# Second attention of a two-layer transformer block: maxima kept in PSUM, the reciprocal one step later, GpSimd's normalisation last in its step, Newton steps for eight batches

## The edit

VectorE writes the maxima into columns 128 to 255 of a PSUM bank instead of SBUF. The reciprocal of batch b moves from the end of step b+3 to step b+4, behind the split. GpSimd's normalisation goes to the end of its step, behind the residual additions, gathers and spread. TensorE's output1 goes ahead of sums1. The statistics run up to eight batches further ahead in a ring of eight rows, so that one chain of 16 instructions serves eight batches instead of four; to get that far ahead, steps 0 to 5 gather and add two or three batches. VectorE's loop is unrolled.

```diff
+NEWTON_ROWS = 2 * RING
+STATS_AHEAD = 2 * RING
...
+def residual_batches(i):
+    if i == 0:
+        return [LEAD]
+    return [b for b in ([2 * i + 4, 2 * i + 5] if i < 5 else [i + STATS_AHEAD + 1]) if b < B]
+
+
+def gather_batches(i):
+    first = {0: [5, 6, 7], 1: [8, 9], 2: [10, 11], 3: [12, 13], 4: [14, 15], 5: [16, 17]}
+    return first[i] if i in first else [b for b in [i + 12] if b < B]
...
-        head_max = sb("head_max", [P, 2, HALF])
...
@@ -482,18 +494,22 @@
                                    ALU.mult).then_inc(s1_norm_p, 1)
 
             def step_c(i, u):
+                if i < 2:
+                    if i == 1:
+                        spread1(0, 0)
+                    for b in gather_batches(i):
+                        gather(b)
+                    for b in residual_batches(i):
+                        add_experts(b)
+                else:
+                    for b in residual_batches(i):
+                        add_experts(b)
+                    for b in gather_batches(i):
+                        gather(b)
+                    if i <= B:
+                        spread1(i - 1, (u - 1) % RING)
                 if 4 <= i <= B + 3:
                     normalise_heads(i - 4, u)
-                if 1 <= i <= B:
-                    spread1(i - 1, (u - 1) % RING)
-
-                if i < RING:
-                    gather(LEAD + 2 * i)
-                    gather(LEAD + 2 * i + 1)
-                if i + LEAD < B:
-                    add_experts(i + LEAD)
-                if RING <= i and i + LEAD + RING < B:
-                    gather(LEAD + RING + i)
...
                 if not known(i) or 5 <= i <= B + 4:
                     copy_oT(i - 5, (u - 5) % RING)
-                if not known(i) or i + LEAD < B:
-                    weigh_experts(i + LEAD, (u + LEAD) % RING)
+                if not known(i):
+                    weigh_experts(i + STATS_AHEAD + 1, (u + STATS_AHEAD + 1) % RING)
+                else:
+                    for b in residual_batches(i):
+                        weigh_experts(b, b % RING)
                 for half in range(2):
                     if not known(i) or 2 <= i <= B + 1:
                         exponent1(i - 2, (u - 2) % RING, half)
 
-            pipelined(act, step_c, B, 7, LEAD)
+            pipelined(act, step_c, B, 7, STATS_AHEAD + 1)
...
+                if values_now:
+                    output1(i - 5, (u - 5) % RING)
                 if sums_now:
                     sums1(i - 3, (u - 3) % RING)
-                if values_now:
-                    output1(i - 5, (u - 5) % RING)
...
+            group_end = {FIRST - 1: (0, FIRST), RING - 1: (FIRST, RING), 2 * RING - 1: (RING, 2 * RING)}
+            for first in range(NEWTON_ROWS, B, NEWTON_ROWS):
+                group_end[first + NEWTON_ROWS - 1] = (first, first + NEWTON_ROWS)
+            newton_done = {b: NEWTON_SEM * (n + 1) for n, (first, end) in enumerate(group_end.values()) for b in range(first, end)}
+
+            def rstd_steps(last):
+                first, seen = group_end[last]
+                base = newton_done[last] - NEWTON_SEM
+                now = slice(first % NEWTON_ROWS, last % NEWTON_ROWS + 1)
...
             def normalise1(b, u):
-                if known(b) and b < FIRST:
-                    dve.wait_ge(s1_newton, NEWTON_SEM)
-                else:
-                    dve.wait_ge(s1_newton, NEWTON_SEM // RING * (b - u) + 2 * NEWTON_SEM)
+                dve.wait_ge(s1_newton, newton_done[b])
...
+            head_max = ps_nat[:, 1, P:2 * P].rearrange("p (a q) -> p a q", a=2)
...
             def split_max(b, u):
-                both = head_max[:].rearrange("p a q -> p (a q)")
+                both = ps_nat[:, 1, P:2 * P]
...
             def step_c(i, u):
-                sums_now = not known(i) or 3 <= i <= B + 2
                 if not known(i) or 2 <= i <= B + 1:
                     max_heads(i - 2, 0)
                     max_heads(i - 2, 1)
                     split_max(i - 2, (u - 2) % RING)
-                if sums_now:
+                if 4 <= i <= B + 3:
+                    invert_sums(i - 4, u)
+                if 3 <= i <= B + 2:
                     half_sums(i - 3, (u - 3) % RING)
-                if not known(i) or 4 <= i <= B + 3:
+                if 4 <= i <= B + 3:
                     normalise_heads(i - 4, u)
                 if not known(i) or FIRST <= i < B:
                     normalise1(i, u)
-                if not known(i) or 6 <= i <= B + 5:
-                    add_output1(i - 6, (u - 6) % RING)
-                if not known(i) or i + RING < B:
-                    residual_stats(i + RING, u)
-                    if u == RING - 1:
-                        rstd_steps(NEWTON_SEM // RING * (i + 1) + NEWTON_SEM, slice(0, RING), i + 1 + RING)
-                if sums_now:
-                    invert_sums(i - 3, (u - 3) % RING)
...
+            for b in range(LEAD):
+                first_residual(b)
+                residual_stats(b)
+                if b in group_end:
+                    rstd_steps(b)
+                if b == FIRST - 1:
+                    for n in range(FIRST):
+                        normalise1(n, n)
+
+            for i in range(B + 7):
+                step_c(i, i % RING)
```

More of the change, by code:

```diff
@@ L121, in xattn_ffn_kernel @@
         stats = sb("stats", [P, B, 6])
-        stats_ring = sb("stats_ring", [P, RING, 6])
+        stats_ring = sb("stats_ring", [P, NEWTON_ROWS, 6])
         mean_var = sb("mean_var", [P, B, 2])
@@ L1344, in first_residual, with residual_stats @@
                                              ALU.mult, ALU.add).then_inc(s1_first, 1)
-            def residual_stats(b, u):
+            def residual_stats(b):
                 if known(b) and b < LEAD:
@@ L1350, in residual_stats @@
                     dve.wait_ge(s1_resid, 2 * (b - LEAD) + 2)
-                wait_past(dve, s1_xn, b - RING + 1)
-                dve.bn_stats(stats_ring[:, u, :],
+                wait_past(dve, s1_xn, b - NEWTON_ROWS + 1)
+                dve.bn_stats(stats_ring[:, b % NEWTON_ROWS, :],
                              x_res[:, bass.ds(b, 1), :].rearrange("p a d -> p (a d)")).then_inc(s1_stats, 1)
-            def rstd_steps(base, now, seen):
+            group_end = {FIRST - 1: (0, FIRST), RING - 1: (FIRST, RING), 2 * RING - 1: (RING, 2 * RING)}
[6 more added lines that the diff above has]
+                now = slice(first % NEWTON_ROWS, last % NEWTON_ROWS + 1)
                 mean, off, v, r = mean_var[:, now, 0], nt[:, now], veps[:, now], rstd[:, now]
@@ L1386, in normalise1 @@
             def normalise1(b, u):
-                if known(b) and b < FIRST:
-                    dve.wait_ge(s1_newton, NEWTON_SEM)
-                else:
-                    dve.wait_ge(s1_newton, NEWTON_SEM // RING * (b - u) + 2 * NEWTON_SEM)
+                dve.wait_ge(s1_newton, newton_done[b])
+                row = b % NEWTON_ROWS
                 wait_past(dve, s1_xt_ps, b - RING + 1)
                 x_b = x_res[:, bass.ds(b, 1), :].rearrange("p a d -> p (a d)")
-                dve.tensor_scalar(xn[:, u, :], x_b, mean_var[:, u, 0:1], rstd[:, u:u + 1], ALU.subtract, ALU.mult).then_inc(s1_xn, 1)
+                dve.tensor_scalar(xn[:, u, :], x_b, mean_var[:, row, 0:1], rstd[:, row:row + 1], ALU.subtract, ALU.mult).then_inc(s1_xn, 1)
             def half_sums(b, u):
@@ L1443, in step_c @@
                     normalise1(i, u)
-                if not known(i) or 6 <= i <= B + 5:
-                    add_output1(i - 6, (u - 6) % RING)
-                if not known(i) or i + RING < B:
-                    residual_stats(i + RING, u)
-                    if u == RING - 1:
-                        rstd_steps(NEWTON_SEM // RING * (i + 1) + NEWTON_SEM, slice(0, RING), i + 1 + RING)
-                if sums_now:
-                    invert_sums(i - 3, (u - 3) % RING)
[L1453 to L1463, removed]
+                for b in residual_batches(i - 1) if i >= 1 else ():
+                    residual_stats(b)
+                if not known(i) or 5 <= i <= B + 4:
+                    add_output1(i - 5, (u - 5) % RING)
+                for b in residual_batches(i - 1) if i >= 1 else ():
+                    if b in group_end:
+                        rstd_steps(b)
+            for b in range(LEAD):
+                first_residual(b)
+                residual_stats(b)
+                if b in group_end:
+                    rstd_steps(b)
+                if b == FIRST - 1:
[3 more added lines that the diff above has]
+                step_c(i, i % RING)
             dve.wait_ge(s1_add, 2 * B)
```

## The computation

```python
x = x + _L0_ffn_ref(_layernorm(x), ...)          # mixture of experts, top 2 of 8
x = x + _L1_xattn_ref(_layernorm(x), ctx_1024, ctx_1024, mask, Wq, Wk, Wv, Wo)

def _L1_xattn_ref(qi, ki, vi, mask, Wq, Wk, Wv, Wo):     # 16 heads of 8
    ...
    scores = jnp.einsum('bhqd,bhkd->bhqk', q, k) / math.sqrt(DK)
    attn = jax.nn.softmax(scores, axis=1)
    x = jnp.einsum('bhqk,bhkd->bhqd', attn, v)
    ...
    return out
```

## The kernel as it stood

| | |
|---|---|
| time before, median of 3 (lowest to highest) | 1077.09 us (1075.41 to 1078.72) |
| the profiled execution: its time, its span | 1073.15 us, 1071.4 us |
| TensorE, VectorE, ScalarE, GpSimd busy, share of the span | 83%, 75%, 47%, 42% |
| maxima (L1407), 64 instructions | first starts at 602.7 us, last at 916.1 us |
| from 740 to 780 us: TensorE, VectorE, ScalarE, GpSimd busy | 32.69, 34.27, 13.70, 31.61 us |
| granted TensorE clock there | 0.96 |
| GpSimd's normalisation (L481), mean of one | 2946 ns |
| VectorE's maxima (L1407), mean of one | 1213 ns, two a step |
| two of TensorE's first shifts of a step (L974), starting 749.32 and 760.17 us | idle before, 3.78 and 1.04 us, until shift_lo L1417 |

### One profiled run, no edit

One profiled execution on the slowest core, in us unless ns is written; L12 is line 12 of the kernel. 1 busy time (PEld: TensorE's weight loads), 2 busy tenths in 40 slices (PEclk: granted clock), 3 DMA queues, 4 the chain that ended last, 5 costly groups with the idle time before them and its releaser, 6 DMA issues.

```text
span 1071.4 us, 23400 instructions
## 1 busy us (share of the span) xinstructions
PE 894.6 (83%) x7015; PEld 613.6 (57%) x7016; DVE 806.5 (75%) x1751; ACT 505.1 (47%) x1401; POOL 451.0 (42%) x408
## 2 busy tenths in 40 slices
PE   3999999996956999999995577887978888657776
PEld 2677777774633666666663355655655556435554
DVE  4799999997566576454544579888888787789996
ACT  3777777774326444444442233333333323155553
POOL 2221121120002632323222778878877634455564
PEclk9999999999785999999998689999999999979997
DMA  3000000070200111111111100000000000000000
GB/s 126 10 12 10 7 10 10 7 280 2 79 1 13 38 42 43 40 43 39 44 37 44 45 25 19 23 15 22 20 17 18 5 5 1 1 1 20 20 18 22
DMA packets 36513, 33.03 MB, mean 31 GB/s; under 512 B 6557, under 2 KB 33181, under 8 KB 36213
## 3 DMA queue, kind: packets, MB, share of 16 engines
q1 hardware_dynamic: 32117, 23.57, 6.8%
q0 software_dynamic: 4352, 8.92, 3.0%
HBM read 23.56 MB, written 8.91 MB: 30 GB/s over the span
## 4 chain that ended last, share of the span: by engine, by line
PE 60%; DVE 28%; issue 6%; ACT 2%; POOL 1%; DMA 1%; DVEq 1%; ACTq 0%; POOLq 0%
PE ps_tr L889 12%; DVE head_max L1407 6%; PE ps_out L904 6%; PE ps_tr L764 6%; PE ps_tr L974 5%; PE ps_nat L775 4%; PE ps_nat L999 4%; PE ps_tr L958 3%; PE ps_out L785 3%; PE ps_nat L897 3%; PE ps_tr L768 3%; DVE shift_hi L1415 3%; DVE blk_scale L1484 2%; DVE probs L1496 2%; DVE probs L1474 1%
## 5 line engine op out<-in xcount | busy, mean ns | idle before, releaser
L560 ACT ACTIVATE probs<-ps_tr,neg_max 128x128 f32<-128x128 f32 x512 | 139.8, 389 | 57.3 <-DVE neg_max L1142 43.3
L442 POOL DMA_INDIRECT xg<-tok_z,slot_tok x72 | 70.4, 977 | 211.7 <-PE ps_in L880 134.4
L889 PE MATMUL ps_tr<-gate_up,xgT 128*128 x288 | 137.6, 601 | 2.1 <-ACT xgT L612 2.1
L481 POOL TENSOR_TENSOR gate_up<-gate_up,head_sum 128x1280 f32<-128x1280 f32 x32 | 94.3, 2946 | 81.2 <-DVE head_sum L1403 81.1
L414 POOL TENSOR_TENSOR slotted<-kT,slot_mask 128x512 f32<-128x512 f32 x32 | 33.3, 1042 | 194.5 <-ACT kT L547 194.5
L1318 DVE COPY y_tile<-ps_out 128x128 f32<-128x128 f32 x72 | 21.0, 292 | 102.1 <-PE ps_out L904 102.1
L1142 DVE TENSOR_REDUCE neg_max<-ps_tr 128x4 f32<-128x512 f32 x128 | 82.1, 682 | 18.2 <-PE ps_tr L768 18.0
L1407 DVE TENSOR_REDUCE head_max<-ps_tr 128x64 f32<-128x1024 f32 x64 | 75.0, 1213 | 26.4 <-PE ps_tr L958 26.3
L673 ACT ACTIVATE gate_up<-ps_tr 128x1024 f32<-128x1024 f32 x64 | 62.9, 1022 | 64.7 <-PE ps_tr L974 64.7
L612 ACT ACTIVATE xgT<-ps_in,beta,gamma 128x128 f32<-128x128 f32 x72 | 33.0, 458 | 126.8 <-PE ps_in L880 126.8
L974 PE MATMUL ps_tr<-shift_hi,identb 128*128 128x512 bf16 x128 | 42.9, 420 | 51.7 <-DVE shift_lo L1417 51.7
(11 more groups left out here) (220 smaller groups left out, 2031.0 us busy)
## 6 DMA issues: line engine op xcount, KB each, us to landing
sorted_y<-y_tile SPq DMA_DIRECT2D x72, 64.0 KB, 1.5
ctxT<-ctxT_dram SPq DMA_DIRECT2D x64, 64.0 KB, 1.8
gate_up<-gate_up_dram SPq DMA_DIRECT2D x1, 4096.0 KB
x_res<-x_dram SPq DMA_DIRECT2D x4, 512.0 KB, 5.7
down<-down_dram SPq DMA_DIRECT2D x1, 2048.0 KB
tok_z<-zn SPq DMA_DIRECT2D x8, 256.0 KB, 2.7
out_dram<-down SPq DMA_DIRECT2D x32, 64.0 KB, 1.6
xg<-tok_z,slot_tok POOLq DMA_INDIRECT x72, 2.5
```

The costliest lines, as they stand in the source:

```text
L481: pool.tensor_tensor(part, part, head_sum[:, u % 2:u % 2 + 1, BY_VECTOR:].broadcast_to([P, H, P - BY_VECTOR]), ALU.mult).then_inc(s1_norm_ ...
L560: ins = act.activation(probs_nat[:, s, j, :], ps_tr[:, s, j * P:(j + 1) * P], ACT.Exp, bias=neg_max[:, u % 2, 4 * s + j:4 * s + j + 1])
L889: pe.matmul(ps_tr[:, 2 * (u % 2) + half, :], xgT[:, u, :], gate_up[:, bass.ds(e, 1), half * F:(half + 1) * F].rearrange("p a f -> p (a f)" ...
```

## Expected

The prediction took a loop through VectorE and TensorE to bound each step of the second attention. From 1077 us it took 24 us for 27 faster steps and added 10 us for the start: 1063 us, range 1048 to 1077.

## Timing with the edit

Run time went up by 5.3%.

The changed kernel takes 1131.63 us (median of 4 runs, 1129.96 to 1137.67), the kernel before beside it 1076.25 us. The ratio is 1.0529, with a 95% interval of 1.0497 to 1.0561: 5.3% slower. The kernel before runs at one of two levels, in 13 later runs at 1072.0 to 1073.1 us or at 1077.2 to 1078.4 us, so a few us between two kernels need care.

The account below looks back on a forecast made before the run.

Parts of the forecast that it names:

- the steady steps: Second attention, 620 to 890 us: steps fall from about 10.2 to 9.3 us, and 27 such steps give 24 us.
- the loop between VectorE and TensorE: Second attention: a step is VectorE's maxima and split, TensorE's shifts and sums, then the next scores, about 10.2 us.
- The check on the normalisation: GpSimd's normalisation, 2.9 us, moved to the end of its step, still ends before the values are wanted.
- The start: First steps of the second attention: extra gathers and additions on GpSimd delay the spread, a loss put at 10 us.
- The split: VectorE's split of the maxima, read from PSUM: 0.87 and 0.49 us become 0.3 each, 0.75 us a step gone.
- The Newton chain: VectorE's chain of 3.3 us: halving the number of chains saves some 2.7 us every eight steps, 0.35 us a step.
- The reciprocal: Moved on VectorE, it leaves the wait for the sums but delays the pair sums: about 0.2 us back, half hidden by output1.
- The way to a slower kernel that the forecast named: GpSimd's normalisation, waiting for VectorE, sets the step: no steady gain, the burst's 10 us stay, 1087 us; slower overall had 0.09.

## Review

### Why the prediction was wrong

**The main cause.** GpSimd's spread of the queries was put behind the residual additions and the gathers of its step. The additions wait for ScalarE, which weighs the experts' rows only after it has copied TensorE's values (output1) of that step; TensorE's next scores wait for the spread, and its next values come behind those scores. That closes a ring: values, copies, weighing, additions, gathers, spread, scores, values. In the changed kernel TensorE waited 43.9 us for the spread (0 before) and GpSimd's additions 84.4 us for ScalarE (5.1 before). With the spread put back ahead of them, and nothing else undone, the kernel took 1084.7 us instead of 1131.6, with 1073.1 us for the kernel before: 47 us of the 59 between changed kernel and before. And the kernel before with GpSimd's order alone changed (additions, gather, spread, normalisation) took 1138.1 us.

**The step of the prediction that failed.** The forecast said that the steady steps would go from 10.2 to 9.3 us, a gain of 24 us. It followed the loop between VectorE and TensorE and checked on GpSimd only that the normalisation would be done before its reader. It never asked what the scores wait for. They wait for the spread, and the steps (from one cast of the maxima to the next) took 12.3 us for 10.3: 29.0 us more over fourteen steps. GpSimd was 79% busy from 740 to 780 us before and 55% after; it did not lack time, it stood waiting in the wrong place. The check on the normalisation failed too, if less visibly: with the spread put back first, it ended 0.1 us before TensorE's values started, and set the step.

**The clock made it dearer.** From 740 to 780 us the granted clock was 0.81, a mix of the two levels (2.4 and 1.2 GHz), against 0.96 before. TensorE was idle 1.64 and 0.89 us ahead of its scores there, and in the first of those steps the weights for four score matmuls took 0.30 us at first and 0.51 us for a later four; the 32 matmuls of the values took 1.94 us at 754.68 and 1.08 us one step later. The ring passes through TensorE's scores and values, so what the clock costs lengthens it again; how much of the 29.0 us that makes, no run separates. With the spread first, the clock from 740 to 780 us was 0.91, and from 700 to 740 us 1.00 against 0.84.

**The start.** Priced at 10 us, it cost 20.3 us in the first four steps, and the first cast came 3.7 us later, 2.1 of them from code ahead of this attention that the change leaves alone. The forecast's reason (two gathers and two additions a step keep GpSimd busy) was not the one at work: with the spread first, the same burst cost 3.1 us over those four steps. The size was wrong because the cause was wrong: the spread's place again.

**The split.** Forecast to fall from 0.87 and 0.49 us to 0.3 each; it took 0.29 and 0.29. This was right in mechanism and size, though the 0.3 us came from no row. The Trainium skill, "SBUF — State Buffer", section "Who interferes with whom", says that VectorE and GpSimd share a pair of SBUF ports under an exclusive lock, and that where both need it the later of the two blocks until the other's instruction ends. The traces agree: before the change, the cast of the step at 758.86 us took 0.92 us and ended 0.08 us behind GpSimd's spread, and the last cast, with no instruction of GpSimd beside it, took 0.23 us:

```profile
917.40 0.23 DVE L1415 CAST shift_hi<-head_max 128x128 bf16<-128x128 f32 x1
```

But it bought little, and no run changed it alone: with the spread first, ordinary steps took 8.7 to 9.2 us against 9.1 to 9.2 us of those before that had no Newton chain, since a ring through GpSimd's normalisation (values, weighing, additions, gathers, normalisation, next values) held them at about 9.1 us. In three steps of the changed kernel, behind the last gather and with additions still to come, the main ring without its gathers took 8.8 us: the scores there still waited 0.17 us for the spread. What VectorE and TensorE alone could do, these traces do not show.

**The Newton chain.** Halving the number of chains was to save 0.35 us a step. With GpSimd now busy without a gap while the chain runs, one instruction of it stalls. In the timeline of the kernel with the spread first:

```profile
744.33 0.17 DVE L1398 SCALAR_TENSOR_TENSOR veps<-veps,nt 128x8 f32<-128x8 f32 x1
744.53 4.40 DVE L1400 TENSOR_SCALAR veps<-veps 128x8 f32<-128x8 f32 x1
...
745.01 2.90 POOL L493 TENSOR_TENSOR gate_up<-gate_up,head_sum 128x1280 f32<-128x1280 f32 x1
...
747.85 1.04 POOL L486 TENSOR_TENSOR slotted<-qT,slot_mask 128x512 f32<-128x512 f32 x1
...
748.97 0.17 DVE L1402 TENSOR_SCALAR rstd<-veps 128x8 int32<-128x8 int32 x1
```

The instruction on 8 elements a partition, neighbours of which take 0.17 us, took 4.40 us, from 744.53 to 748.93, and ended as GpSimd's spread did (748.89), behind its normalisation. That step took 15.0 us and the next 11.4, so eight steps cost about 8 us over the ordinary 9.1. Before, two chains in eight steps cost 2.1 + 2.2 us each, the step after included: 8.6 us. The saving was eaten there; in the changed kernel too one instruction each of two chains took 4.57 and 4.45 us, where the median is 0.17.

**The reciprocal.** The forecast charged it 0.2 us a step, half hidden, for standing ahead of the pair sums. Behind the last gather it cost 0.6: with the spread first and the reciprocal late, most steps there took 9.8 us, with the reciprocal put back as well 9.2 us, and the kernel took 1079.7 us instead of 1084.7.

**What the forecast did not have** is that the two engines' shares of the normalisation slow each other once they run side by side. Near the end of the changed kernel:

```profile
912.97 3.87 POOL L493 TENSOR_TENSOR gate_up<-gate_up,head_sum 128x1280 f32<-128x1280 f32 x1
914.02 3.65 DVE L1447 TENSOR_TENSOR gate_up<-gate_up,head_sum 128x768 f32<-128x768 f32 x1
```

GpSimd's share starts first and ends at 916.84; VectorE's starts 1.05 us later and takes 3.65 us, ending at 917.67, which is GpSimd's end and 0.83 us, about its own 0.94 us when undisturbed. The two do not share, one waits. GpSimd's share in turn takes 3.87 us instead of 2.88, having started while VectorE's pair sums, with two inputs in SBUF, still ran. VectorE's share took some 3.65 us twelve times in the changed kernel, nine times with the spread first and the reciprocal back, and once in the kernel before: so the late reciprocal alone does not make it. What makes the two meet was not isolated: GpSimd's normalisation stands last in its step in the first two of these, but also in the kernel before with GpSimd's order alone changed, where VectorE's share was long once. Behind the last gather the changed kernel gained nothing: most of its steps took 9.8 to 10.1 us, and steps 19 to 31 together 129.4 us, 128.8 before.

**The way to a slower kernel that the forecast named** was GpSimd setting the step, through a late normalisation, at 1087 us. GpSimd did set the step, but through the spread. The normalisation's ring is real and comes next: it shows once the spread is first, at 1084.7 us.

**Still open:** the kernel with the spread first and the reciprocal back is 0.4% above the one before. In its trace the first cast of a maximum comes 5.6 us later (610.9 for 605.3 us), but 4.0 of these are there already at GpSimd's first gather of this attention (583.43 for 579.44 us), in code that is the same in both; the clock from 300 to 400 us was 0.78 for 0.83. From that gather on, it takes 494.8 us and the kernel before 492.0. The first four steps take 2.9 us more, the last thirteen 2.6 us less, and the part behind the last cast 1.9 us more (4.8 with the spread first alone); why that part is longer was not tried. Nor was it tried what the Newton steps and the two shares cost with the normalisation moved away from them.

### What to carry to other kernels

When work moves within an engine's list, follow every item behind it and ask two things of each: which engine waits for this item, and for whom does the item ahead of it wait? An item with an urgent reader belongs ahead of items that wait for others, even where its engine has 20% of its time free. And where VectorE and GpSimd both work on SBUF, look at which of their instructions run side by side: VectorE's share of the normalisation took 0.94 us by itself and 3.65 us beside GpSimd's.

### What the runs showed of the hardware

A VectorE instruction can be held by GpSimd for much longer than one instruction of GpSimd. The 4.40 us above end not with the normalisation, at 747.91 us, but with the spread that followed it without a gap, at 748.89 us; and the instruction had started 0.48 us ahead of the normalisation, beside a gather of GpSimd that ran from 744.05 to 744.99. This is longer than by the rule of the Trainium skill cited for the split, where the later of the two waits for one instruction of the other. Five of the traces hold twelve such instructions of a Newton chain: each started during a gather, took 4.37 to 4.57 us, and ended within 0.05 us of the end of the second GpSimd instruction behind that gather.

In the kernel before with GpSimd's order alone changed, shift_lo, which has both inputs in SBUF there, was held 2.87 us by the normalisation. The same section of the Trainium skill, "Who interferes with whom" in "SBUF — State Buffer", says that an instruction of VectorE with two SBUF inputs contends with one of GpSimd that reads SBUF; the trace agrees, as shift_lo took 0.29 us undisturbed, and 0.29 us whenever its first input lay in PSUM. A long GpSimd instruction can thus be the price of a small VectorE instruction beside it, and a chain of 16 dependent ones gives it many chances.
